# A small power on GpSimd behind every second indexed transfer of two feed-forward layers

## The chip, the cores and the metric
One core of a Trainium2 chip runs the whole program in one launch. The metric is the device time of that launch in microseconds (us). A core has five engines with instruction queues of their own: TensorE (matmuls, "PE" in the profile, its weight loads "PEld"), VectorE ("DVE"), ScalarE ("ACT"), GpSimd ("POOL") and SyncE ("SP", here a queue for transfers only). They run side by side and meet at semaphores.

## The reference
Three layers follow each other on 4096 tokens of 256 numbers. The first and the third are the same feed-forward layer, a mixture of 16 experts of which each token takes 4, plus a shared expert; the second is a state-space mixing layer ("attention" here). The changed lines belong to the feed-forward layers.

```python
def _moe_forward(x, ...):
    tidx, tw = _route(x, router_weight, e_bias)
    h = jax.nn.silu(x @ gate_w) * (x @ up_w)
    yo = h @ down_w
    routed = sum over the 4 chosen experts of tw * yo
    return routed + shared

x = x + 0.5 * _L0_ffn_ref(_layernorm(x), ...)
x = x + _L0_attn_ref(_layernorm(x), ...)
x = x + 0.5 * _L0_ffn_ref(_layernorm(x), ...)
```

## The kernel before
`ffn_stage` is built twice, for the first layer (`fresh`, "first stage" below) and for the third ("second stage"); `attn_stage` stands between. The work of the feed-forward layer runs in these steps.

- The tokens are normalized into `xn`, 32 blocks of 128 tokens, and the router gives each token four experts. VectorE turns the choices into row numbers, `rows[g]`: four per token, in a buffer `xg` in HBM whose rows are sorted by expert. The blocks are cut into three groups of 12, 12 and 8 (`GB`).
- GpSimd *scatters*: `scatter(g, b)` issues four indexed transfers, one for each of the four choices, that write the 128 rows of block `b` into `xg`. `scatter_group(g)` does this for all blocks of a group, after a wait for VectorE's rows of that group. Between the first blocks of group 0 it also computes `rstd_of(t)`, a power that the normalizing of later tiles needs.
- SyncE loads the sorted rows back in quads of four tiles (`load_quad`); the first load of a group waits until the group's scatters have landed (`scattered[g]`). TensorE goes over pairs of tiles (`gate_up`, `turn_h`, `down`), in slots written out by `Slots`; ScalarE copies each result into one of four buffers `yo` (`take_y`), and SyncE stores them to `yg` in HBM (`store_y`). SyncE's queue holds `load_quad` and `store_y` in one order: `store_y(n)`, and behind each even `n` a load. `take_y` waits until an earlier store has freed its buffer, and `down` waits for `take_y`.
- GpSimd *fetches*: `gather_group(g)` waits until all rows that the group can need are stored, and then issues four indexed transfers for each block, from `yg` into one of four buffers of `gbuf` (`GBUF`). From the fifth block on, a block first waits for the combine that frees its buffer.
- VectorE *combines*: `combine(g, b)` adds the four fetched rows of each token with their weights to `xin` (line 844). The combines of groups 0 and 1 stand in VectorE's order at fixed slots, one for each 1.6 slots of TensorE's pairs, between the gates (`gate`, line 820) and the copies (`take_hT`, line 828) that TensorE waits for. Those of group 2 come last, in the first stage between instructions of the attention's start and in the second at the program's end.

`rest()` computes one power on 128 partitions, of a constant one and a constant -0.5, into its own number of `idle`. No instruction reads `idle`, and no semaphore counts it. In the scatters a rest stands ahead of every second block of group 0 but the first, and ahead of every block but the first in groups 1 and 2 (`REST_SCATTER`); in the fetches there is none (`REST_GATHER`).

At the end of group 1's fetches and among those of group 2, the first stage's GpSimd hands over to the attention's GpSimd code (`next(other, None)`), which computes, among others, `at_rstd` (line 1479), a power that VectorE's normalizing `at_xn` waits for.

Of the kernel before, what the change touches and what calls it, by code (L numbers as in the profile page):

```python
# [8 lines left out]
P = 128  # L9
# [11 lines left out]
NB = TOK // P  # L21
# [14 lines left out]
XQ = 4  # L36
YO = 4
GBUF = 4
REST_SCATTER = (2, 1, 1)
REST_GATHER = (0, 0, 0)  # L40
PIECES_W = [(0, SH), (SH, SH + 6), (SH + 6, SH + 11), (SH + 11, NU)]
FIRST_NORMALIZE = {("route", 5): 3, ("both", 6): 4, ("both", 8): 5, ("shared", 2): 6, ("shared", 3): 7}
SECOND_NORMALIZE = {("route", 1): 2, ("shared", 2): 3, ("both", 6): 4, ("both", 8): 5, ("route", 10): 6, ("shared", 4): 7}
# [161 lines left out]
def ffn_stage(nc, whole, consts, label, base, banks, src, dst, scratch, w, shared_sems, nth, spots=None):  # L205
# [4 lines left out]
    def sb(name, shape, dt=F32):  # L210
        return places.put(name, shape, dt, spots and spots[name])
# [59 lines left out]
    bias = sb("bias", [P, E])  # L271
    later = sb("later", [P, GROUPS])
    half_neg = sb("half_neg", [P, SUB])
    idle = sb("idle", [P, 2 * NB])
    bn = sb("bn", [P, SUB, 6])
    mv = sb("mv", [P, NT, SUB, 2])
    var = sb("var", [P, NT, SUB])
# [160 lines left out]
    def gpsimd(pool, other):  # L438
        G = nc.gpsimd
        pool.wait_ge(consts["ready"], consts["count"])  # L440
        G.memset(half_neg[:], -0.5).then_inc(init_done, 1)
        G.memset(seg_long[:], 1.0).then_inc(init_done, 1)
        G.memset(seg_short[:], 1.0).then_inc(init_done, 1)
        G.memset(sign[:], 1.0).then_inc(init_done, 1)
        pool.wait_ge(init_done, 4)
        if fresh:
            G.memset(blank, 0.0).then_inc(init_done, 1)
        G.memset(seg_long[:, :, 0:1], 0.0).then_inc(init_done, 1)
        G.memset(seg_short[:, :, 0:1], 0.0).then_inc(init_done, 1)
        G.memset(sign[:, E - 1::E], 1.0 - E).then_inc(init_done, 1)  # L450
        pool.wait_ge(init_done, 7 + fresh)

        yield

        def rstd_of(t):
            pool.wait_ge(var_ready, t + 1)
            G.tensor_tensor(rstd[:, t], var[:, t], half_neg[:], ALU.pow).then_inc(rstd_ready, 1)

        rests = [0]

        def rest():

            G.tensor_tensor(idle[:, rests[0]:rests[0] + 1], ones_m[:, 0:1], half_neg[:, 0:1], ALU.pow)
            rests[0] += 1

        def scatter(g, b):
            if REST_SCATTER[g] and b and b % REST_SCATTER[g] == 0:
                rest()
            for k in range(4):
                G.indirect_dma_start(xg[0:USED[g] * P, :], bass.IndirectOffsetOnAxis(ap=rows[g][:, b, k:k + 1], axis=0),  # L470
                                     xn[:, SUB * TILE0[g] + b, :], None, bounds_check=USED[g] * P - 1,
                                     oob_is_err=False).then_inc(scattered[g], 16)

        def scatter_group(g):
            pool.wait_ge(rows_ready, g + 1)
            if fresh:
                pool.wait_ge(filled[g], 16 * (FILL[g + 1] - FILL[g]))
            for b in range(GB[g]):
                scatter(g, b)
                if fresh and g == 0 and b < 4:  # L480
                    rstd_of(4 + b)
                if not fresh and g == 0 and b in (1, 2, 4, 6):
                    rstd_of({1: 4, 2: 5, 4: 6, 6: 7}[b])

        def gather_group(g):
            upto = USED[g] // 2
            for s in range(YO):
                pool.wait_ge(yo_stored[s], 16 * len(range(s, upto, YO)))
            for b in range(GB[g]):
                n = SUB * TILE0[g] + b  # L490
                if n >= GBUF:
                    pool.wait_ge(combined, n - GBUF + 1)
                if REST_GATHER[g] and b and b % REST_GATHER[g] == 0:
                    rest()
                for k in range(4):
                    G.indirect_dma_start(gbuf[:, n % GBUF, k, :], None, yg[0:USED[g] * P, :],  # L496
                                         bass.IndirectOffsetOnAxis(ap=rows[g][:, b, k:k + 1], axis=0),
                                         bounds_check=USED[g] * P - 1,
                                         oob_is_err=False).then_inc(gathered[n % GBUF], 16)
                if g == NG - 1 and b in (2, 3, 4):  # L500
                    next(other, None)

        if fresh:
            for t in range(4):
                rstd_of(t)
        else:
            for t in range(4):
                rstd_of(t)
                yield

        next(other, None)
        scatter_group(0)
        next(other, None)
        scatter_group(1)
        scatter_group(2)
        next(other, None)
        gather_group(0)
        gather_group(1)
        next(other, None)
        gather_group(2)  # L520

    def scalar(act, other):
# [506 lines left out]
    def tensor(pe, other):  # L1029
# [124 lines left out]
        for s, slot in enumerate(SLOTS.slots):  # L1154
# [40 lines left out]
            if slot.last and (kind, n) in LAST[1:]:  # L1195
                next(other, None)

    return dict(sync=sync, gpsimd=gpsimd, scalar=scalar, vector=vector, tensor=tensor, places=places,
                stored=stored, yo_stored=yo_stored, part_out=part_out)

# [1116 lines left out]
def program(nc, x, in_proj, out_proj, conv_w, conv_b, ln_w, ln_b, A, A_pairs, gate_up, down, router, e_bias, out):  # L2317
# [8 lines left out]
    with ExitStack() as whole:  # L2326
# [23 lines left out]
        for r in range(PER):  # L2350
# [6 lines left out]
        base = (nc.sbuf_base + 31) // 32 * 32  # L2357
        banks = [whole.enter_context(nc.psum_tensor(f"ps{i}", [P, 2, TILE], F32)) for i in range(4)]
        f1 = ffn_stage(nc, whole, consts, "f1", base, banks, x, x1, rows, ffn_w, shared_sems, 0)
        at = attn_stage(nc, whole, consts, "at", f1, banks, x1, x2,  # L2360
                        dict(x_rows=scratch("x_rows", [DI, P]), bc_rows=scratch("bc_rows", [2, P, 2, TILE])), attn_w,
                        [s for name, s in shared_sems.items() if not name.startswith(("scattered", "gathered"))])
        f2 = ffn_stage(nc, whole, consts, "f2", base, banks, x2, out, rows, ffn_w, shared_sems, 1,
                       second_spots(f1["places"].of, at["places"].of))

# [76 lines left out]
```

## Time and profile before

| What | Value |
|---|---|
| median of 3 runs | 1474.24 us (1471.83 to 1475.95) |
| profiled execution | 1473.67 us, its span 1471.9 us |
| TensorE matmul busy | 1281.0 us, 87% of the span |
| VectorE busy | 895.1 us, 61% |
| ScalarE busy | 626.2 us, 43% |
| GpSimd busy | 957.1 us, 65%, 1002 instructions |
| mean granted clock of TensorE | 0.945 of full speed |

The busy times are sums over three layers. The first feed-forward layer takes about the first 480 us of the span, the attention lies between it and some 1000 us, and the third layer is the rest. The chain of waits, which the profile follows back from the last instruction, has TensorE in 47% of the span, VectorE in 17%, GpSimd in 12%, and "issue" (time in which an engine waited for nothing that the profile shows) in 13%.

### The profile page before, as it was taken

The numbers are of one execution on the slowest core, as the hardware profiler recorded it, in microseconds if no ns is written. First come the engines' busy times: TensorE is split into PE (matmuls) and PEld (weight loads), VectorE is DVE, ScalarE is ACT, GpSimd is POOL, SyncE is SP. The second block draws the span as 40 slices with busy tenths as digits, with TensorE's granted clock in tenths as the row PEclk, the third lists the DMA queues.
The fourth block names the chain that finished last, engine by engine and source line by source line (L and its number), as shares of the span: only waits on it lengthen the run. The fifth ranks groups of instructions, "written<-read, shape, count | busy, mean of one in ns | idle before, by whom it ended". The sixth has DMA issues, their size and how long they took to land.

```text
span 1471.9 us, 23048 instructions
## 1 busy us (share of the span) xinstructions
PE 1281.0 (87%) x6904; PEld 1104.0 (75%) x6904; DVE 895.1 (61%) x2190; ACT 626.2 (43%) x1088; POOL 957.1 (65%) x1002
## 2 busy tenths in 40 slices
PE   5797979999977599999999999996988399999990
PEld 5695868888865478888888887785877288888880
DVE  5765722354637997878878887767557312354553
ACT  2153324444424456666556566561342034444330
POOL 3577872374748497887978879531757780374766
PEclk9798999999988999999999999998979799999995
DMA  9974476587744200000001000204434375587753
GB/s 358 402 264 165 158 259 206 189 282 240 243 147 169 80 20 29 30 30 15 30 16 43 29 0 30 80 30 161 183 129 165 98 249 177 194 268 253 233 171 113
DMA packets 86917, 218.41 MB, mean 148 GB/s; under 512 B 16272, under 2 KB 28560, under 8 KB 85904
## 3 DMA queue, kind: packets, MB, share of 16 engines
q1 hardware_dynamic: 62224, 149.82, 28.6%
q0 software_dynamic: 24576, 67.14, 14.3%
q8 instruction: 60, 0.98, 0.3%
q14 instruction: 57, 0.47, 0.1%
HBM read 109.43 MB, written 107.48 MB: 147 GB/s over the span
## 4 chain that ended last, share of the span: by engine, by line
PE 47%; DVE 17%; issue 13%; POOL 12%; DMA 6%; ACT 3%; POOLq 0%; DVEq 0%; SPq 0%; ACTq 0%; another core or an unknown queue 0%
PE ps L1083 9%; PE ps L1117 7%; POOL xg L470 6%; PE ps L1088 5%; POOL f_gbuf L496 4%; PE ps L1051 4%; DMA f_gbuf<-yg,f_rows 4%; DVE at_xs L1855 4%; PE ps L2055 3%; PE ps L2057 3%; PE ps L2056 3%; PE ps L2116 3%; DVE f_xin L844 2%; PE ps L1067 2%; DMA yg<-f_yo 1%
## 5 line engine op out<-in xcount | busy, mean ns | idle before, releaser
L496 POOL DMA_INDIRECT f_gbuf<-yg,f_rows x256 | 268.4, 1048 | 229.7 <-DMA yg<-f_yo 153.9
L470 POOL DMA_INDIRECT xg<-f_xn,f_rows x256 | 253.6, 991 | 128.3 <-issue 70.7
L1083 PE MATMUL ps<-f_wgu,f_xT 128*128 x1248 | 298.4, 383 | 1.1 <-DVE f_hT L824 1.1
L1083 PEld LDWEIGHTS ps<-f_wgu,f_xT 128*128 128x128 f32 x1248 | 227.8, 193 | 26.0 <-issue 1.3
L820 DVE TENSOR_TENSOR f_h<-ps,f_sg 128x256 f32<-128x256 f32 x156 | 66.0, 423 | 268.6 <-ACT f_sg L548 268.0
L1117 PE MATMUL ps<-f_wd,f_hT 128*128 x624 | 164.9, 388 | 49.2 <-ACT f_yo L557 32.4
L548 ACT ACTIVATE f_sg<-ps 128x256 f32<-128x256 f32 x156 | 59.8, 383 | 315.1 <-PE ps L1083 315.1
L1117 PEld LDWEIGHTS ps<-f_wd,f_hT 128*128 128x128 f32 x624 | 118.5, 193 | 71.0 <-issue 55.6
L844 DVE SCALAR_TENSOR_TENSOR f_xin<-f_gbuf,f_w,f_xin 128x256 f32<-128x256 f32 x256 | 128.2, 501 | 70.0 <-DMA f_gbuf<-yg,f_rows 63.1
L1088 PE MATMUL ps<-f_xT,f_wgu_sh 128*128 128x256 f32 x512 | 131.9, 412 | 22.0 <-DVE f_hT L824 22.0
L1855 DVE SCALAR_TENSOR_TENSOR at_xs<-at_raw,at_taps,at_xs 128x512 f32<-128x512 f32 x136 | 136.1, 1003 | 7.0 <-POOL at_xs L1506 4.3
L535 ACT COPY f_xT<-ps 128x512 f32<-128x512 f32 x212 | 123.2, 581 | 38.7 <-PE ps L1051 21.1
L1088 PEld LDWEIGHTS ps<-f_xT,f_wgu_sh 128*128 128x128 f32 x512 | 104.0, 210 | 37.8 <-issue 23.1
L557 ACT COPY f_yo<-ps 128x512 f32<-128x512 f32 x156 | 94.3, 605 | 41.6 <-DMA yg<-f_yo 41.6
L2116 PE MATMUL ps<-at_wout,at_ynT_hi 128*128 128x256 f32 x512 | 97.9, 292 | 5.3 <-DVE at_ynT_lo L1864 5.2
L1051 PE MATMUL ps<-ident,f_xq 128*128 128x128 f32 x624 | 96.1, 278 | 7.3 <-DVE f_words L796 3.7
L1505 POOL TENSOR_SCALAR at_tap<-at_raw,at_taps 128x512 f32<-128x512 f32 x56 | 93.2, 1664 | 5.6
L2116 PEld LDWEIGHTS ps<-at_wout,at_ynT_hi 128*128 128x128 f32 x512 | 81.1, 195 | 11.2 <-DVE at_ynT_lo L1864 8.3
L551 ACT ACTIVATE f_sg<-ps 128x256 f32<-128x256 f32 x64 | 24.4, 383 | 146.4 <-PE ps L1088 146.3
L1051 PEld LDWEIGHTS ps<-ident,f_xq 128*128 128x128 f32 x624 | 74.8, 143 | 10.2 <-issue 5.2
L1548 POOL TENSOR_TENSOR at_S_split<-at_S,at_S_split 64x1024 fp32r<-64x1024 f32 x31 | 74.2, 2394 | 10.7 <-ACT at_S_split L1741 10.5
L1506 POOL TENSOR_TENSOR at_xs<-at_xs,at_tap 128x512 f32<-128x512 f32 x56 | 75.9, 1356 | 4.7
(258 smaller groups left out, 2693.7 us busy)
## 6 DMA issues: line engine op xcount, KB each, us to landing
f_xq<-xg SPq DMA_DIRECT2D x78, 512.0 KB, 4.5
yg<-f_yo SPq DMA_DIRECT2D x156, 256.0 KB, 4.1
xg<-f_gbuf SPq DMA_DIRECT2D x39, 512.0 KB, 16.4
f_wgu<-in_gate_up SPq DMA_DIRECT2D x4, 1280.0 KB, 15.5
f_xin<-in_x SPq DMA_DIRECT2D x8, 512.0 KB, 7.1
xg<-f_xn,f_rows POOLq DMA_INDIRECT x256
f_gbuf<-yg,f_rows POOLq DMA_INDIRECT x256, 3.9
x<-f_xin SPq DMA_DIRECT2D x8, 512.0 KB, 3.9
```

The costliest lines, as they stand in the source:

```text
L470: G.indirect_dma_start(xg[0:USED[g] * P, :], bass.IndirectOffsetOnAxis(ap=rows[g][:, b, k:k + 1], axis=0), xn[:, SUB * TILE0[g] + b, :], N ...
L496: G.indirect_dma_start(gbuf[:, n % GBUF, k, :], None, yg[0:USED[g] * P, :], bass.IndirectOffsetOnAxis(ap=rows[g][:, b, k:k + 1], axis=0), ...
L535: A.copy(xT[:, k % 2], turned(k)).then_inc(xT_ready, 1)
L557: A.copy(yo[:, n % YO, :], y_ps[:, yy % 2]).then_inc(y_out, 1)
L844: ins = V.scalar_tensor_tensor(out=xin[:, n // SUB, n % SUB, :], in0=gbuf[:, n % GBUF, k, :], scalar=w4[g][:, b, k:k + 1], in1=xin[:, n // ...
L1051: last = T.transpose(turned(k)[:, c:c + P], of[s][:, d * P:(d + 1) * P], ident[:])
L1083: last = T.matmul(gu_ps[:, j % 2, s * 2 * P:(s + 1) * 2 * P], x_of(k, s, d), weight(wgu[:, :, d, :], experts[s]), start=(d == 0), stop=(d ...
L1088: last = T.matmul(gu_ps[:, j % 2, half * 2 * P:(half + 1) * 2 * P], wgu_sh[:, experts[0], d, half * P:(half + 1) * P], xT[:, k % 2, 2 * d ...
L1117: last = T.matmul(y_ps[:, yy % 2, s * D:(s + 1) * D], hT[:, i % 4, s * P:(s + 1) * P], weight(wd if kind == "routed" else wd_sh, experts[i ...
L1505: link(G.tensor_scalar(tap0[:], raw[:, j % 2, 0:TILE], taps[:, j, 0:1], None, ALU.mult))
L1855: ins = V.scalar_tensor_tensor(out=acc, in0=raw[:, j % 2, k:k + TILE], scalar=taps[:, j, k:k + 1], in1=acc, op0=ALU.mult, op1=ALU.add)
L2116: nc.tensor.matmul(xu_ps[:, 0, 0:D], ynT_hi[:, j, :], wout[:, j, i, :], start=(j == 0 and i == 0), stop=False)
```

## The change
The tables `REST_SCATTER` and `REST_GATHER` go. Both loops over the four transfers of a block now call `rest()` behind the second and behind the fourth, in all groups. `idle` grows from 64 to 128 numbers per partition.

```diff
-REST_SCATTER = (2, 1, 1)
-REST_GATHER = (0, 0, 0)
+RESTS = 4 * NB
...
-    idle = sb("idle", [P, 2 * NB])
+    idle = sb("idle", [P, RESTS])
...
         def scatter(g, b):
-            if REST_SCATTER[g] and b and b % REST_SCATTER[g] == 0:
-                rest()
             for k in range(4):
                 G.indirect_dma_start(xg[0:USED[g] * P, :], ...
                                      oob_is_err=False).then_inc(scattered[g], 16)
+                if k % 2:
+                    rest()
...
                 if n >= GBUF:
                     pool.wait_ge(combined, n - GBUF + 1)
-                if REST_GATHER[g] and b and b % REST_GATHER[g] == 0:
-                    rest()
                 for k in range(4):
                     G.indirect_dma_start(gbuf[:, n % GBUF, k, :], None, yg[0:USED[g] * P, :],
...
                                          oob_is_err=False).then_inc(gathered[n % GBUF], 16)
+                    if k % 2:
+                        rest()
```

On GpSimd, where the scatters of group 0 (`f_rows_150`) end and those of group 1 (`f_rows_151`) begin in the first stage, this stood before:

```order
L470 DMA xg<-f_xn,f_rows_150 8192x256 x8
L1512 TENSOR_SCALAR at_rate<-at_rate 128x1
L470 DMA xg<-f_xn,f_rows_151 14336x256 x4
L463 TENSOR_TENSOR f_idle<-ones,f_half_neg 128x1
L470 DMA xg<-f_xn,f_rows_151 14336x256 x4
```

and this now (the line numbers have moved by up to three):

```order
L467 DMA xg<-f_xn,f_rows_150 8192x256 x2
L462 TENSOR_TENSOR f_idle<-ones,f_half_neg 128x1
L1511 TENSOR_SCALAR at_rate<-at_rate 128x1
L467 DMA xg<-f_xn,f_rows_151 14336x256 x2
L462 TENSOR_TENSOR f_idle<-ones,f_half_neg 128x1
L467 DMA xg<-f_xn,f_rows_151 14336x256 x2
```

Two transfers now go out between two rests, in both groups alike, and a rest also stands behind the last transfer of a group. On GpSimd, at the fetches of groups 0 to 2 (`f_rows_150` to `f_rows_152`) in the first stage, where the attention's at_rstd stands behind group 1's, before:

```order
L496 DMA f_gbuf<-yg,f_rows_150 128x256 x48
L496 DMA f_gbuf<-yg,f_rows_151 128x256 x48
L1520 MEMSET at_raw 128x3 x2
L1521 MEMSET at_m_full 128x512
L1479 TENSOR_TENSOR at_rstd<-at_var,at_half_neg 128x4
L496 DMA f_gbuf<-yg,f_rows_152 128x256 x12
```

and the end of group 1's now:

```order
L493 DMA f_gbuf<-yg,f_rows_151 128x256 x2
L462 TENSOR_TENSOR f_idle<-ones,f_half_neg 128x1
L1519 MEMSET at_raw 128x3 x2
L1520 MEMSET at_m_full 128x512
L1478 TENSOR_TENSOR at_rstd<-at_var,at_half_neg 128x4
L493 DMA f_gbuf<-yg,f_rows_152 128x256 x2
L462 TENSOR_TENSOR f_idle<-ones,f_half_neg 128x1
```

Runs of 48 fetches are now 24 pairs with a rest behind each, and at_rstd stands behind the last of them. The other engines keep their order.

## Rows read from the trace of the kernel before

**Rows 1.** The page's groups of instructions: GpSimd's fetches and scatters.
```profile
L496 POOL DMA_INDIRECT f_gbuf<-yg,f_rows x256 | 268.4, 1048 | 229.7 <-DMA yg<-f_yo 153.9
L470 POOL DMA_INDIRECT xg<-f_xn,f_rows x256 | 253.6, 991 | 128.3 <-issue 70.7
```

**Rows 2.** Groups by shape, of GpSimd: the power in `rest()`.
```profile
L463 POOL TENSOR_TENSOR f_idle<-ones,f_half_neg 128x1 f32<-128x1 f32 x46 | 27.7, 603 | 0.4
```

**Rows 3.** Chain of waits, first stage: start us, us, what.
```profile
187.39 3.36 DMA xg<-f_xn,f_rows
190.76 0.32 SPq L378
```

**Rows 4.** Timeline of TensorE: start, us, what, [idle before and who ended it].
```profile
196.39 2.07 PE L1117 MATMUL ps<-f_wd,f_hT 128*128 x4 [7.15 <-ACT f_yo L557]
...
319.47 1.13 PE L1117 MATMUL ps<-f_wd,f_hT 128*128 x4 [0.36 <-DVE f_hT L828]
...
1180.68 2.07 PE L1117 MATMUL ps<-f_wd,f_hT 128*128 x4 [25.30 <-ACT f_yo L557]
```

**Rows 5.** Timeline of VectorE, combines and the attention's normalizing.
```profile
316.62 2.05 DVE L844 SCALAR_TENSOR_TENSOR f_xin<-f_gbuf,f_w,f_xin 128x256 f32<-128x256 f32 x4 [2.79 <-DMA f_gbuf<-yg,f_rows]
...
346.36 2.05 DVE L844 SCALAR_TENSOR_TENSOR f_xin<-f_gbuf,f_w,f_xin 128x256 f32<-128x256 f32 x4 [2.43 <-DMA f_gbuf<-yg,f_rows]
...
423.02 1.38 DVE L1820 TENSOR_SCALAR at_xn<-at_x_ln,at_mv,at_rstd 128x256 f32<-128x256 f32 x4 [12.28 <-POOL at_rstd L1479]
...
1341.57 2.04 DVE L844 SCALAR_TENSOR_TENSOR f_xin<-f_gbuf,f_w,f_xin 128x256 f32<-128x256 f32 x4 [2.30 <-DMA f_gbuf<-yg,f_rows]
```

**Rows 6.** Timeline of GpSimd, fetches and the attention's start.
```profile
421.93 1.05 POOL L1479 TENSOR_TENSOR at_rstd<-at_var,at_half_neg 128x4 f32<-128x4 f32 x1
...
473.43 2.49 POOL L1484 TENSOR_TENSOR at_g<-at_bc,at_tab 128x512 f32<-128x512 f32 x2
...
497.51 1.27 POOL L1490 TENSOR_TENSOR at_m_lo<-at_m_full,at_m_hi 128x512 fp32r<-128x512 f32 x1 [4.18 <-ACT at_m_hi L1639]
505.92 0.19 POOL L1503 TENSOR_TENSOR at_raw<-at_carry,at_zeros 128x3 f32<-128x3 f32 x1 [7.14 <-ACT at_xs L1647]
...
1422.73 1.00 POOL L496 DMA_INDIRECT f_gbuf<-yg,f_rows  x1 [5.31 <-DMA yg<-f_yo]
...
1463.46 1.00 POOL L496 DMA_INDIRECT f_gbuf<-yg,f_rows  x1 [0.30 <-issue]
```

**Rows 7.** Timeline of GpSimd, scatters.
```profile
75.65 1.04 POOL L457 TENSOR_TENSOR f_rstd<-f_var,f_half_neg 128x4 f32<-128x4 f32 x1 [1.33 <-DVE f_var L637]
...
131.20 0.80 POOL L463 TENSOR_TENSOR f_idle<-ones,f_half_neg 128x1 f32<-128x1 f32 x1
...
160.49 1.04 POOL L470 DMA_INDIRECT xg<-f_xn,f_rows  x1 [0.19 <-issue]
161.84 0.97 POOL L470 DMA_INDIRECT xg<-f_xn,f_rows  x1 [0.30 <-issue]
...
164.38 0.98 POOL L470 DMA_INDIRECT xg<-f_xn,f_rows  x1 [0.31 <-issue]
165.36 0.59 POOL L463 TENSOR_TENSOR f_idle<-ones,f_half_neg 128x1 f32<-128x1 f32 x1
166.14 1.04 POOL L470 DMA_INDIRECT xg<-f_xn,f_rows  x1 [0.19 <-issue]
...
1106.30 0.97 POOL L470 DMA_INDIRECT xg<-f_xn,f_rows  x1 [12.80 <-DVE f_rows L771]
```

**Rows 8.** Chain of waits, the attention's start.
```profile
472.90 3.33 DVE f_xin L844
```

**Rows 9.** Source view of the fetches, 278 to 346 us and 1422 to 1470 us.
```profile
DMA to landing us min/median/max: 3.1/4.5/5.7
...
DMA to landing us min/median/max: 2.7/2.9/4.2
```

**Rows 10.** Chain of waits, two pairs of tiles one slot apart.
```profile
331.25 1.73 PE ps L1083 x8
334.50 1.73 PE ps L1083 x8
```

## The prediction
> **What bounds the kernel now.** I went from the groups of instructions to the chain of waits and then to the timelines of the engines on it. The groups show GpSimd's two costly lines, 256 scatters and 256 fetches at about 1 us each [rows 1]. The small power that the change multiplies, which I call a rest, stands 46 times at 603 ns in the scatters and nowhere in the fetches [rows 2]. So the question is at which places TensorE waits for GpSimd's next transfer. There are four kinds.
>
> First, the scatter of group 1. The chain runs along its last scatter at 187.39, its landing, and SyncE's load at 190.76 [rows 3]. That load stands in SyncE's queue ahead of the stores of results; ScalarE waits for those stores' buffers, TensorE for ScalarE: 7.15 us in the first stage and 25.30 in the second [rows 4]. The transfers of group 1 are not merely busy, their end releases TensorE.
>
> Second, the fetches of group 0. VectorE's combines stand in order among the gates that TensorE needs. When a combine waited 2.79 us for its fetch, TensorE stood still for 0.36, so VectorE has 2.79 - 0.36 = 2.43 us to spare; the last combine of the group waited 2.43 us, in the second stage 2.30 [rows 4, 5]. Nothing is left there: a fetch that is later by x makes TensorE later by x, or by x - 0.13.
>
> Third, behind group 1's fetches in the first stage GpSimd computes at_rstd at 421.93, and VectorE waited 12.28 us for it with gates queued behind [rows 5, 6]. Fourth, the tail: the last 32 fetches run from 1422.73 to 1463.46, one each 1.31 us, with nothing else to do [rows 6].
>
> **What a rest costs.** In a block of four scatters with one rest, the steps from 160.49 to 166.14 take 5.65 us; four without one would take 4 x (0.97 + 0.30), about 5.1. The rest leaves 0.78 us between two transfers (165.36 to 166.14) in place of 0.30, and the transfer behind it takes 1.04 in place of 0.97: 0.48 + 0.07 = 0.55 us [rows 7]. I take 0.55 for fetches too: they have the same gap of 0.30 and nearly the same length, 1.00 [rows 6], so this row is the nearest. The dear end is the longest rest, 0.80 instead of 0.59, hence 0.76 us. The cheap end is below nothing: if the transfer queue set the pace, a rest would fill time that issues would wait anyway (third rival).
>
> **The terms.** New is a rest behind each second transfer, 24 in a group of 12 blocks and 16 in the last group, and the old ones go.
> - First stage, scatters. Up to the last scatter of group 1 there are 24 + 23 rests for 5 + 11 before: 31 more, 17.05 us. One wait of 1.33 us before rstd goes, since GpSimd now comes to it later [rows 7]. 15.7 us. The first loads of group 0 come some 9 us later as well, but TensorE is still ready at its place of waiting ahead of the new release, so this lies beside it.
> - First stage, fetches of group 0. 23 rests precede the last fetch: 12.65 us, all exposed.
> - First stage, fetches of group 1. They begin when TensorE has made the rows they need, so the delay so far shifts them. 24 rests precede at_rstd: 13.2 us.
> - First stage, last group's fetches. 16 rests, 8.8 us, beside the start of the attention. GpSimd stands idle 4.18 and 7.14 us right behind them [rows 6], together more than 8.8, and that is the cover: I take 0. If it goes, at most 8.8 us come back.
> - Second stage, scatters. Group 0 gets 19 more rests, 10.45 us, but GpSimd stood idle for 12.80 us ahead of group 1, waiting for its rows [rows 7]. That hides it. Group 1 has 23 rests for 11: 12 x 0.55 = 6.6 us on TensorE's long wait.
> - Second stage, fetches of group 0: 12.65 - 0.13 = 12.5 us.
> - Second stage, fetches of group 1. The tenth combine is the last one ahead of the final routed result. 2 x 9 + 1 = 19 rests precede its fetch: 10.45 us; VectorE's margin could take 0 to 2.4 of it, I take 0.
> - Tail: 15 rests precede the last fetch, 8.25 us.
>
> The last group's scatters also end later, but their rows are loaded some 20 pairs of tiles after those of group 1, so they stay beside TensorE's work; 0. rstd for later tiles slips by 1 to 5 us in both stages, while what follows it still waits for TensorE's order; 0. The memory for the powers' results grows by 64 numbers; 0. Nothing waits on a rest, and its result is never read: it acts only by holding GpSimd's queue, with SyncE's loads and VectorE's combines behind it.
>
> The sum is 15.7 + 12.65 + 13.2 + 6.6 + 12.5 + 10.45 + 8.25 = 79.4 us, from 147 rests that lie on the path (31, 23, 24, 12, 23, 19, 15). The profiled execution took 1473.67 us, with a span of 1471.9, and the median of the runs is 1474.24: the same within 0.6. 1473.67 + 79.4 = 1553.0.
>
> **The rivals.** *Dearer rests beside combines.* Fetches overlap VectorE's combines, and the two can hold each other up: a combine that takes 0.5 us took 3.33 while GpSimd's at_g ran beside it [rows 6, 8]. If each of the 104 exposed fetch rests costs 0.76, that is 104 x 0.21 = 22 us more: 1575. Against it, a rest reads one number per partition, at_g 512.
> The Trainium skill (SBUF — State Buffer, "Who interferes with whom") says that a VectorE instruction with two SBUF inputs and a GpSimd instruction that reads SBUF use one read interface, and whichever comes second waits for the whole of the other. The combine's row agrees. By that rule a rest that meets a combine (2.05 us in some 6.3) waits half of 0.5: 104 x 0.33 x 0.25 = 8.6 us more, an estimate, 1562.
>
> *VectorE or TensorE has more room than I see.* If the fetches of group 0 in both stages and of group 1 in the second were covered, because transfers in a slower stream land sooner (2.9 us in the tail, 4.5 in the first group [rows 9]) and TensorE catches up between combines, then scatters, at_rstd and tail remain: 15.7 + 13.2 + 6.6 + 8.25 = 43.75, or 1517. Against it stands the spent margin [rows 5]: the code puts a combine in each 1.6 slots, a slot takes 3.25 us [rows 10], so they come each 5.2 us, as fast as four fetches at 1.30, and 6.3 us for four falls behind block by block. Sooner landing alone gives 1.6 us a group.
>
> *The transfers pace the queue: not slower.* Then GpSimd's issue is held by transfers that are still under way, the rests fall into that time, and a thinner stream lands sooner. The place is the fetches, whose sum of 268.4 us stands above 256 at the usual 1.00 [rows 1, 6]: 12.4 us given back, with 1.6 us of landing in three groups 4.8 more: 1473.67 - 17.2 = 1456. It decides if the transfer behind a rest comes out shorter by 0.55 or more. In the scatters it came out 0.07 longer [rows 7], which speaks against it.
>
> **How the numbers follow.** The forecast, every rest at about 0.55 and on the path as listed, gets 0.70 and reaches from 1538 (sooner landing and VectorE's margin given back) to 1565. Dearer rests get 0.13, covered fetches 0.10, the paced queue 0.05; 0.02 is left for the attention's start losing its cover on top. From 1520 to 1578 takes in the forecast with both bounds, most of the dear case and the upper half of the covered one, leaving out less than 0.2. About 0.3% is what a measurement can tell from no change, and only the paced queue comes near or beyond it: faster 0.05, same 0.02, slower 0.93.
>
> **What would show it.** Rests: 256 at 0.6 us, 5.65 + 0.55 = 6.2 us for a block of scatters and 6.3 for fetches. TensorE's wait for f_yo should grow from 7.2 us to between 14 and 23 in the first stage, and in the second stay between 23 and 32, ending 6.6 us later relative to group 1's rows. VectorE should wait for each combine's fetch, TensorE for VectorE in pieces of 1 to 2 us through both groups' fetches, and the tail should take 49 us from the first to the last fetch. I am wrong if the fetch behind a rest is shorter than 0.9 us, if TensorE has no waits for f_hT between the first fetch and the last combine of group 0, or if the attention's start shows new waits for GpSimd.

## The result, and the profile after

The changed kernel takes 1551.55 us (median of 8 runs, 1547.23 to 1556.94) against 1473.48 for the kernel before (8 runs, 1471.83 to 1475.95): 1.053 times as long, 95% interval 1.0514 to 1.0546, or 78.1 us more. The forecast was 1553.0. The profiled execution took 1547.55 us with a span of 1545.7; against the profiled 1473.67 before that is 73.9 more, so the sums below, which compare the two traces, add up to that and not to 78.1.

The page's groups of instructions of the changed kernel answer to [rows 1] and [rows 2]; behind the bar stand busy us, mean ns of one, and the idle time ahead with what ended it.

```profile
L493 POOL DMA_INDIRECT f_gbuf<-yg,f_rows x256 | 272.9, 1066 | 197.1 <-DMA yg<-f_yo 134.1
L467 POOL DMA_INDIRECT xg<-f_xn,f_rows x256 | 259.2, 1013 | 107.8 <-issue 61.6
...
L1116 PE MATMUL ps<-f_wd,f_hT 128*128 x624 | 168.8, 394 | 92.1 <-DVE f_hT L827 47.7
...
L843 DVE SCALAR_TENSOR_TENSOR f_xin<-f_gbuf,f_w,f_xin 128x256 f32<-128x256 f32 x256 | 129.8, 507 | 133.3 <-DMA f_gbuf<-yg,f_rows 126.5
...
L462 POOL TENSOR_TENSOR f_idle<-ones,f_half_neg 128x1 f32<-128x1 f32 x256 | 155.3, 607 | 4.4
```

The rests now number 256, at the length they had before (607 ns, before 603). GpSimd's transfers became longer by 18 and 22 ns in the mean. The increase shows on the two engines that wait: VectorE's idle time ahead of its combines, ended by a fetch, doubled from 63.1 to 126.5 us, and TensorE's ahead of the `down` matmuls, about half of it now ended by VectorE's `f_hT`, went from 49.2 to 92.1. These two lines were before:

```profile
L1117 PE MATMUL ps<-f_wd,f_hT 128*128 x624 | 164.9, 388 | 49.2 <-ACT f_yo L557 32.4
L844 DVE SCALAR_TENSOR_TENSOR f_xin<-f_gbuf,f_w,f_xin 128x256 f32<-128x256 f32 x256 | 128.2, 501 | 70.0 <-DMA f_gbuf<-yg,f_rows 63.1
```

The page's summary of the chain that ended last, by engine and by line:

```profile
PE 39%; POOL 28%; DVE 13%; issue 12%; DMA 4%; ACT 3%; POOLq 1%; DVEq 0%; SPq 0%; ACTq 0%; another core or an unknown queue 0%
POOL f_gbuf L493 11%; POOL xg L467 9%; PE ps L1082 7%; POOL f_idle L462 6%; PE ps L1116 5%; PE ps L1087 4%; PE ps L2054 4%; PE ps L2056 3%; PE ps L2055 3%; DVE at_xs L1854 3%; PE ps L1050 3%; PE ps L2115 3%; DMA f_gbuf<-yg,f_rows 2%; DVE f_xin L843 1%; PE ps L1066 1%
```

GpSimd's share went from 12% to 28% and TensorE's from 47% to 39%. The rests themselves, whose result no one reads, are 6% of the chain.

The same chain in pieces, in the first stage, at the end of group 1's scatters (start us, us, what); it answers to [rows 3].

```profile
201.29 0.58 POOL f_idle L462
...
203.39 2.43 DMA xg<-f_xn,f_rows
...
205.84 0.32 SPq L377
...
206.20 4.45 DMA yg<-f_yo
...
211.50 2.07 PE ps L1116 x4
```

It is the path of the kernel before, 16.0 us later: last scatter (187.39 then, 203.39 now), its landing, SyncE's load, a store behind it, and TensorE. Now a rest stands in it between the scatters.

TensorE's timeline answers to [rows 4]: start, us, what, and in brackets the idle time before it and who ended it.

```profile
211.50 2.07 PE L1116 MATMUL ps<-f_wd,f_hT 128*128 x4 [21.74 <-ACT f_yo L556]
...
322.61 1.13 PE L1116 MATMUL ps<-f_wd,f_hT 128*128 x4 [2.08 <-DVE f_hT L827]
...
342.39 1.12 PE L1116 MATMUL ps<-f_wd,f_hT 128*128 x4 [1.33 <-DVE f_hT L827]
...
357.15 2.07 PE L1116 MATMUL ps<-f_wd,f_hT 128*128 x4 [4.75 <-DVE f_hT L827]
...
1224.40 2.07 PE L1116 MATMUL ps<-f_wd,f_hT 128*128 x4 [22.71 <-ACT f_yo L556]
```

The wait behind the scatters tripled in the first stage (7.15 to 21.74) and hardly changed in the second (25.30 to 22.71), where TensorE itself came later to it (see the last point on the prediction). Through the fetches of group 0, where the longest wait of this kind was 0.36 us, there are now three of 1.33 to 4.75 us.

VectorE's timeline, a combine of group 0 and the normalizing behind at_rstd; it answers to [rows 5].

```profile
307.35 2.10 DVE L843 SCALAR_TENSOR_TENSOR f_xin<-f_gbuf,f_w,f_xin 128x256 f32<-128x256 f32 x4 [1.84 <-DMA f_gbuf<-yg,f_rows]
...
354.29 2.05 DVE L843 SCALAR_TENSOR_TENSOR f_xin<-f_gbuf,f_w,f_xin 128x256 f32<-128x256 f32 x4 [5.64 <-DMA f_gbuf<-yg,f_rows]
...
461.88 1.38 DVE L1819 TENSOR_SCALAR at_xn<-at_x_ln,at_mv,at_rstd 128x256 f32<-128x256 f32 x4 [15.90 <-POOL at_rstd L1478]
```

GpSimd's timeline answers to [rows 6] and [rows 7]: a pair of scatters, a pair of fetches, the end of group 1's fetches, the start of the second stage's group 1, and the first and the last fetch of the tail.

```profile
162.87 0.97 POOL L467 DMA_INDIRECT xg<-f_xn,f_rows  x1 [0.30 <-issue]
163.85 0.58 POOL L462 TENSOR_TENSOR f_idle<-ones,f_half_neg 128x1 f32<-128x1 f32 x1
164.62 1.04 POOL L467 DMA_INDIRECT xg<-f_xn,f_rows  x1 [0.18 <-issue]
...
307.21 1.01 POOL L493 DMA_INDIRECT f_gbuf<-yg,f_rows  x1 [0.30 <-issue]
308.25 0.58 POOL L462 TENSOR_TENSOR f_idle<-ones,f_half_neg 128x1 f32<-128x1 f32 x1
309.00 1.05 POOL L493 DMA_INDIRECT f_gbuf<-yg,f_rows  x1 [0.17 <-issue]
...
460.83 1.01 POOL L1478 TENSOR_TENSOR at_rstd<-at_var,at_half_neg 128x4 f32<-128x4 f32 x1
...
1142.97 1.04 POOL L467 DMA_INDIRECT xg<-f_xn,f_rows  x1 [1.54 <-DVE f_rows L770]
...
1488.08 1.05 POOL L493 DMA_INDIRECT f_gbuf<-yg,f_rows  x1 [2.89 <-issue]
...
1537.26 1.01 POOL L493 DMA_INDIRECT f_gbuf<-yg,f_rows  x1 [0.30 <-issue]
```

From a scatter to the next one behind a rest, 162.87 to 164.62, are 1.75 us; without a rest it was 0.97 + 0.30 = 1.27. The scatter behind is 1.04 instead of 0.97. In the fetches it is 307.21 to 309.00, 1.79, and 1.05 behind, in place of 1.31 and 1.00. That makes 0.55 and 0.53 us for a rest. Over a whole group it is a little less: group 0's fetches of the first stage take 74.49 us from the first to the last in place of 62.37, 12.12 for 23 rests or 0.53 each.

### The profile page after: what moved, and what is told of

It is laid out like the page before. It is cut to its first block, busy times and chain, and to the rows that moved or that the text cites. A ratio compares the mean times of both kernels' runs of the same rounds, so it can differ in the third digit from the quotient of the medians.

```text
span 1545.7 us, 23258 instructions
## 1 busy us (share of the span) xinstructions
PE 1293.1 (84%) x6904; PEld 1112.3 (72%) x6904; DVE 893.2 (58%) x2190; ACT 626.5 (41%) x1088; POOL 1094.0 (71%) x1212
## 4 chain that ended last, share of the span: by engine, by line
PE 39%; POOL 28%; DVE 13%; issue 12%; DMA 4%; ACT 3%; POOLq 1%; DVEq 0%; SPq 0%; ACTq 0%; another core or an unknown queue 0%
POOL f_gbuf L493 11%; POOL xg L467 9%; PE ps L1082 7%; POOL f_idle L462 6%; PE ps L1116 5%; PE ps L1087 4%; PE ps L2054 4%; PE ps L2056 3%; PE ps L2055 3%; DVE at_xs L1854 3%; PE ps L1050 3%; PE ps L2115 3%; DMA f_gbuf<-yg,f_rows 2%; DVE f_xin L843 1%; PE ps L1066 1%
## 5 line engine op out<-in xcount | busy, mean ns | idle before, releaser
L493 POOL DMA_INDIRECT f_gbuf<-yg,f_rows x256 | 272.9, 1066 | 197.1 <-DMA yg<-f_yo 134.1
L467 POOL DMA_INDIRECT xg<-f_xn,f_rows x256 | 259.2, 1013 | 107.8 <-issue 61.6
L1082 PE MATMUL ps<-f_wgu,f_xT 128*128 x1248 | 303.1, 387 | 0.0
L1082 PEld LDWEIGHTS ps<-f_wgu,f_xT 128*128 128x128 f32 x1248 | 231.1, 196 | 26.2
L1116 PE MATMUL ps<-f_wd,f_hT 128*128 x624 | 168.8, 394 | 92.1 <-DVE f_hT L827 47.7
L843 DVE SCALAR_TENSOR_TENSOR f_xin<-f_gbuf,f_w,f_xin 128x256 f32<-128x256 f32 x256 | 129.8, 507 | 133.3 <-DMA f_gbuf<-yg,f_rows 126.5
L462 POOL TENSOR_TENSOR f_idle<-ones,f_half_neg 128x1 f32<-128x1 f32 x256 | 155.3, 607 | 4.4
L2115 PEld LDWEIGHTS ps<-at_wout,at_ynT_hi 128*128 128x128 f32 x512 | 80.7, 194 | 10.9 <-DVE at_ynT_lo L1863 8.0
```

The costliest lines, as they stand in the source:

```text
L843: ins = V.scalar_tensor_tensor(out=xin[:, n // SUB, n % SUB, :], in0=gbuf[:, n % GBUF, k, :], scalar=w4[g][:, b, k:k + 1], in1=xin[:, n // ...
L1082: last = T.matmul(gu_ps[:, j % 2, s * 2 * P:(s + 1) * 2 * P], x_of(k, s, d), weight(wgu[:, :, d, :], experts[s]), start=(d == 0), stop=(d ...
L1116: last = T.matmul(y_ps[:, yy % 2, s * D:(s + 1) * D], hT[:, i % 4, s * P:(s + 1) * P], weight(wd if kind == "routed" else wd_sh, experts[i ...
L2115: nc.tensor.matmul(xu_ps[:, 0, 0:D], ynT_hi[:, j, :], wout[:, j, i, :], start=(j == 0 and i == 0), stop=False)
```

## The experiments

Three questions were open. Do the two halves of the change cost what their terms say? Is the price GpSimd's own time, or something that any instruction between two transfers does to the transfer queue? And are the places named as exposed exposed, and the place named as covered covered? All changes are given against the runs of the kernel before on the same chip (medians 1474.76 for the first four runs, 1473.29 for the rest).

### The two halves apart

The first kernel is the changed one without the rests in the fetches:

```diff
                                          oob_is_err=False).then_inc(gathered[n % GBUF], 16)
-                    if k % 2:
-                        rest()
```

> Rests behind every second scatter as in the change, none in the fetches. If each place costs by itself (theory): the scatter terms alone, read from the change's profile as 15.1 us in the first stage and 5.8 in the second, so about 1473.5 + 21 = 1494 (1489 to 1499), and TensorE's waits for f_hT in the fetches fall back to about 1 us per group. If the places cover each other (a later scatter is caught up in the fetches, or the fetches only wait because the scatters are late): clearly below 1485, or above 1505.

The second is the kernel before, its old rests left in the scatters, with the new ones in the fetches:

```diff
-    idle = sb("idle", [P, 2 * NB])
+    idle = sb("idle", [P, 4 * NB])
...
                                          oob_is_err=False).then_inc(gathered[n % GBUF], 16)
+                    if k % 2:
+                        rest()
```

> Rests behind every second fetch as in the change, scatters as before. If each place costs by itself: 12.0 + 11.8 + 10.9 + 10.3 + 8.5 = 53.5 us, so about 1527 to 1531, and together with the run of the scatter rests the two increases make the whole change's 78 within 5. If the fetches' rests are mostly covered by VectorE's and TensorE's room, as the rival said: 1473.5 + 13 + 8 = 1495 or less. If rests cost more beside combines: 1540 and above.

Measured: 1500.03 us for the scatters alone (ratio 1.0168, 1.0151 to 1.0185; 25.3 us more), and 1527.1 for the fetches alone (1.0356, 1.0338 to 1.0373; 52.3 more). Together 77.6, where the whole change costs 78.1: the two halves add up, so neither hides behind the other. The rival of covered fetches would have left the fetches in group 0 and in the second stage free; it is out. TensorE's timeline of the kernel with scatter rests alone, the wait behind group 1's scatters in the first stage and the longest one in group 0's fetches:

```profile
211.88 2.07 PE L1114 MATMUL ps<-f_wd,f_hT 128*128 x4 [20.34 <-ACT f_yo L554]
...
338.69 1.13 PE L1114 MATMUL ps<-f_wd,f_hT 128*128 x4 [0.67 <-DVE f_hT L825]
```

The same two places in the kernel with fetch rests alone:

```profile
195.39 2.07 PE L1119 MATMUL ps<-f_wd,f_hT 128*128 x4 [7.25 <-ACT f_yo L559]
...
342.21 2.07 PE L1119 MATMUL ps<-f_wd,f_hT 128*128 x4 [5.29 <-DVE f_hT L830]
```

Each wait grows with its own half of the change and with no other.

The scatters' 25.3 us are more than their two terms make (15.7 + 6.6 = 22.3) and more than the same scatters cost in the trace of the whole change (14.5 + 5.8, below). With 1500.03 the run also lies 1 us above what was expected of it. The excess lies in the second stage: in this kernel's trace the scatters held up the fetches by 9.3 us there. The rows of the second stage's group 1 let GpSimd start 83.9 us after group 0's first scatter here, 82.4 in the kernel before and 80.7 in the changed kernel, whose scatters are the same. So this place moves by some 3 us between executions, for a reason that was not looked for.

### No rests, and a cheaper instruction in their place

The third kernel is the changed one without its rests, and so also without the 46 of the kernel before:

```diff
-                if k % 2:
-                    rest()
...
-                    if k % 2:
-                        rest()
```

> No rest anywhere. If a rest only holds GpSimd's queue: the 46 rests of the kernel before go too, of which 11 in each stage stand on the path of group 1's scatters, 11 x 0.55 = 6 us each, in the first stage plus about 1 us of group 0's until group 1's rows become the bound: about 1473.5 - 13 = 1460 (1457 to 1464), faster than both kernels. If the rests of the kernel before do something useful (a thinner stream of scatters that lands sooner or leaves the loads room): no faster than 1471, and scatters that take longer than 1 us or land later.

The fourth has rests at all 256 places of the change, with a memset of the same number in place of the power:

```diff
-            G.tensor_tensor(idle[:, rests[0]:rests[0] + 1], ones_m[:, 0:1], half_neg[:, 0:1], ALU.pow)
+            G.memset(idle[:, rests[0]:rests[0] + 1], 0.0)
```

> At every place of the change a memset of one number per partition (about 0.1 us in other rows) in place of the power (0.6 us). If the price is the power's own time: the memset fits into the 0.30 us that lie between two transfers anyway, the price falls from 0.53 to some 0.05 to 0.1 us, and with some 174 of them on the path the time is 1460 + 9 to 17 = 1469 to 1477. If the price is the interruption (changing between transfers and an instruction on tensors): near the change's time, 1530 to 1550.

Measured: 1462.24 us without rests (ratio 0.9912, 0.9895 to 0.9929; 12.5 us less than the kernel before), and 1461.18 with 256 memsets (0.9898, 0.988 to 0.9915). The memsets cost nothing that can be measured, less than either end of what was expected. GpSimd's timeline of the kernel with memsets shows why, in the scatters and in the tail:

```profile
161.76 0.98 POOL L467 DMA_INDIRECT xg<-f_xn,f_rows  x1 [0.30 <-issue]
162.73 0.13 POOL L462 MEMSET f_idle<- 128x1 f32 x1
163.04 1.05 POOL L467 DMA_INDIRECT xg<-f_xn,f_rows  x1 [0.19 <-issue]
...
1423.64 1.00 POOL L493 DMA_INDIRECT f_gbuf<-yg,f_rows  x1 [0.30 <-issue]
1424.64 0.12 POOL L462 MEMSET f_idle<- 128x1 f32 x1
1424.94 1.00 POOL L493 DMA_INDIRECT f_gbuf<-yg,f_rows  x1 [0.19 <-issue]
```

Both kernels hold the larger `idle`, so its size is not what costs time. The kernel without rests, in the scatters and the tail:

```profile
161.27 0.98 POOL L467 DMA_INDIRECT xg<-f_xn,f_rows  x1 [0.30 <-issue]
162.55 0.98 POOL L467 DMA_INDIRECT xg<-f_xn,f_rows  x1 [0.30 <-issue]
...
1422.05 1.00 POOL L491 DMA_INDIRECT f_gbuf<-yg,f_rows  x1 [0.30 <-issue]
1423.35 1.00 POOL L491 DMA_INDIRECT f_gbuf<-yg,f_rows  x1 [0.30 <-issue]
```

Between two transfers GpSimd stands for 0.30 us. A memset of 0.12 takes the first part of that, 0.19 are left, and the next transfer starts as it would have: 1423.64 to 1424.94 is 1.30 us, as 1422.05 to 1423.35. By these two lengths, what an instruction costs here is its length above some 0.12 us, and what it adds to the transfer behind: for the power about 0.58 less 0.12, and 0.05. That an instruction stands between two transfers costs nothing; the time is the power's own. The rival of the paced queue had fallen with the time of the changed kernel already.

### Rests behind the last group's fetches alone

This is the kernel before, with the larger `idle` and new rests in the fetches of group 2 of both stages:

```diff
                                          oob_is_err=False).then_inc(gathered[n % GBUF], 16)
+                    if k % 2 and g == NG - 1:
+                        rest()
```

> Scatters as before, rests only behind the fetches of the last group of both stages. Theory: in the second stage's tail 15 rests are on the path, 8.5 us; in the first stage 16 rests, 8.8 us, are hidden by GpSimd's idle time at the attention's start, 0. About 1482 (1479 to 1485). If that cover is not real: both stages pay, 1473.5 + 17 = 1490.

Measured: 1483.69 us (ratio 1.0075, 1.0058 to 1.0091; 10.4 us more). The timeline of GpSimd: the first fetch of that group in the first stage, the first scatter of the second stage, and the last fetch.

```profile
438.43 1.07 POOL L496 DMA_INDIRECT f_gbuf<-yg,f_rows  x1 [16.58 <-DMA yg<-f_yo]
...
1022.54 1.14 POOL L470 DMA_INDIRECT xg<-f_xn,f_rows  x1 [21.31 <-DVE f_rows L773]
...
1472.49 1.00 POOL L496 DMA_INDIRECT f_gbuf<-yg,f_rows  x1 [0.30 <-issue]
```

In the kernel before the first two stand at 439.87 and 1023.94: 584.1 us apart in both kernels, though the fetches between them took 61.8 us instead of 52.3. The 16 rests in the first stage are covered by the attention's start, as the prediction took it; in the changed kernel GpSimd's idle times of 4.18 and 7.14 us [rows 6] have shrunk to none and 1.41, so little of the cover is left. The same 16 in the second stage stand at the end of the program: its 32 fetches take 49.14 us instead of 40.73, 8.4 more. The rest came up ahead of the second stage's fetches, where the code is that of the kernel before.

### The changed kernel with later combines in group 0

The prediction held the fetches of group 0 to be exposed because VectorE's combines come as fast as four fetches without a rest, and have no margin. Then combines that begin four slots later should hide the rests of that group, with nothing else changed.

```diff
-        return self.of_pair(USED[g] // 2 - 1) + DOWN_ROUTED + COMBINE + 8 * b // 5
+        return self.of_pair(USED[g] // 2 - 1) + DOWN_ROUTED + COMBINE + (4 if g == 0 else 0) + 8 * b // 5
```

> The change with all its rests, but VectorE's combines of group 0 come four slots (13 us) later in both stages. If the fetch rests of group 0 cost because VectorE waits for a fetch with TensorE's gates behind it: those waits vanish there, and with them most of 12.0 + 10.9 us; TensorE waits under 1 us for f_hT between the first and the last fetch of group 0: about 1551.5 - 23 = 1529 (1526 to 1535). If TensorE is slow there for another reason (transfers, clock), the time stays within 1545 to 1555.

Measured: 1531.61 us (ratio to the kernel before 1.0397, 1.0379 to 1.0414), 19.9 less than the changed kernel (16.3 between the two profiled executions). The chain of this kernel, towards the end of group 0's fetches:

```profile
361.61 1.73 PE ps L1082 x8
...
364.86 1.73 PE ps L1082 x8
...
368.10 1.74 PE ps L1082 x8
```

It runs along TensorE, one slot each 3.25 us [rows 10]; no wait of TensorE for `f_hT` over 0.3 us is left between the first fetch of group 0 (293.67) and that of group 1 (373.81). Group 1's fetches start 10.35 us earlier than in the changed kernel, and by the second stage's group 1 the gain is 16.6. From the first fetch of group 0 to that of group 1 it is 80.1 us in the first stage and 80.9 in the second, where the changed kernel took 91.2 and 90.3 and the kernel before 79.2 and 79.4: of the 12.0 and 10.9 us that group 0's rests had cost, 0.9 and 1.5 are left. So they cost time almost only by the slots of the combines; group 1's, whose slots did not move, still cost theirs. The later slots were not tried in the kernel before; there TensorE waits for `f_hT` in these two stretches for 0.36 and 0.78 us in all, so they had little to give back.

### A version faster than both

Two things were open to gain: the 46 rests of the kernel before, and VectorE's wait for at_rstd, which GpSimd computes only behind all of group 1's fetches [rows 5, 6]. This kernel has no rests and hands over to the attention behind block 8 of group 1's fetches instead of behind block 11.

```diff
-                if g == NG - 1 and b in (2, 3, 4):
+                if g == NG - 1 and b in (2, 3, 4) or g == 1 and b == 8:
                     next(other, None)
...
         gather_group(1)
-        next(other, None)
```

> No rest anywhere, and the attention's first at_rstd stands behind the ninth block of group 1's fetches in place of behind the twelfth. If VectorE's wait for at_rstd is set by GpSimd's queue: it shrinks by the 15 us of three blocks of fetches, TensorE's wait of 10 us in front of the attention mostly goes, and the time is 7 to 10 us below the kernel without rests, 1450 to 1454. If another wait takes its place at once (the last combines, which then still wait for the last fetches): within 3 us of the kernel without rests.

Measured: 1449.02 us (ratio to the kernel before 0.9828, 0.9812 to 0.9845), 24.3 less than the kernel before, where the one without rests is 12.5 less, and 1 us below what was expected. The second half, some 12 us, is about the wait for at_rstd, which was 12.36 us in the kernel without rests. VectorE's timeline shows the normalizing there, and then in this kernel, without a wait ahead of it:

```profile
416.20 1.38 DVE L1815 TENSOR_SCALAR at_xn<-at_x_ln,at_mv,at_rstd 128x256 f32<-128x256 f32 x4 [12.36 <-POOL at_rstd L1474]
...
405.25 1.37 DVE L1814 TENSOR_SCALAR at_xn<-at_x_ln,at_mv,at_rstd 128x256 f32<-128x256 f32 x4
```

GpSimd's shows the power with the next fetch right behind it:

```profile
400.39 1.05 POOL L1473 TENSOR_TENSOR at_rstd<-at_var,at_half_neg 128x4 f32<-128x4 f32 x1
401.64 1.08 POOL L491 DMA_INDIRECT f_gbuf<-yg,f_rows  x1 [0.19 <-issue]
```

A rest of double length was not tried.

## Why the prediction was right

The table takes one instruction on GpSimd as the mark of each place, in both traces; "added" is what its delay grew by since the mark ahead of it.

| Mark | before | after | later by | added | term |
|---|---|---|---|---|---|
| first fetch of group 0, first stage | 278.44 | 292.96 | 14.5 | 14.5 (scatters) | 15.7 |
| first fetch of group 1 | 357.65 | 384.16 | 26.5 | 12.0 (group 0) | 12.65 |
| first fetch of group 2 | 439.87 | 478.21 | 38.3 | 11.8 (group 1, at_rstd) | 13.2 |
| first scatter, second stage | 1023.94 | 1062.29 | 38.4 | 0.0 (last group) | 0 |
| first fetch of group 0, second stage | 1273.40 | 1317.54 | 44.1 | 5.8 (scatters) | 6.6 |
| first fetch of group 1 | 1352.80 | 1407.82 | 55.0 | 10.9 (group 0) | 12.5 |
| first fetch of group 2 | 1422.73 | 1488.08 | 65.4 | 10.3 (group 1) | 10.45 |
| last fetch | 1463.46 | 1537.26 | 73.8 | 8.45 (tail) | 8.25 |

Every term is there, at its place, and the last group's, set at zero, is zero. The sum was 79.4, the traces give 73.8 (the span grew by 73.8 too), and the medians of the runs 78.1. That the forecast lies within 1.5 us of the median is in part luck: in the traces all terms but the tail's and the zero are smaller than forecast, and the profiled execution was among the fastest of the changed kernel (1547.23 to 1556.94); where the others took longer, no trace shows.

- **The price of a rest.** 0.55 us was taken from the scatters, and it holds at 0.51 to 0.56. The fetches of groups 0 and 1 in both stages come out at 0.51 to 0.53 (from the first to the last issue they grew by 11.78 to 12.19 us, for 23 rests), the tail at 8.45 / 15 = 0.56. This is about 0.6 us of each fetch term.
- **The scatters.** TensorE's wait for `f_yo` ended 15.1 us later (196.39 to 211.50). The cover in the second stage was counted right: GpSimd's wait ahead of group 1 shrank from 12.80 to 1.54 us and was not used up. Of these 11.3 us some 9.6 are the added rests, forecast at 10.45, and 1.7 come of group 1's rows, which were ready sooner in that execution (80.7 us after group 0's first scatter, 82.4 before).
- **Group 0's fetches.** The waits of TensorE came as forecast in kind, but as a few larger pieces (2.08, 1.33, 4.75) rather than pieces of 1 to 2 us. That the term came out at 12.0 and 10.9 rather than 12.65 and 12.5 may have one more reason beside the price: in the first stage the fetches landed in 3.9 us (median) against the 4.5 of [rows 9]. Of the 1.6 us a group that the prediction gave to this at most, that is 0.6.
- **at_rstd.** 460.83 against 421.93 [rows 6] is 38.9 us later. VectorE's wait for it went from 12.28 to 15.90 only, since the gates ahead of it came late as well; the term was the largest miss of the first stage (13.2, measured 11.8).
- **The rivals.** Dearer rests beside combines exist, but cost little. VectorE's timeline, a combine of four instructions, and GpSimd's, a rest that began 0.04 us behind it:

```profile
358.77 2.06 DVE L843 SCALAR_TENSOR_TENSOR f_xin<-f_gbuf,f_w,f_xin 128x256 f32<-128x256 f32 x4 [1.10 <-DMA f_gbuf<-yg,f_rows]
...
358.81 0.87 POOL L462 TENSOR_TENSOR f_idle<-ones,f_half_neg 128x1 f32<-128x1 f32 x1
```

  The combine's first instruction ran for 0.50 us, and the rest took 0.87 in place of 0.58: it ended 0.42 us behind that instruction. This holds through the trace. Where a rest begins inside such an instruction, of a combine or of the attention's `at_xs`, more than 0.03 us behind its start, it ends some 0.42 us behind that instruction's end or takes its own 0.58, whichever is later; this gives the length of 127 of the 128 rests among the fetches within 0.05 us. The rest at 308.25, inside the combine that began at 307.35, takes 0.58, since the instruction that it met had only 0.11 us to go. The rule of the Trainium skill (SBUF — State Buffer, "Who interferes with whom"), by which the second of a VectorE instruction with two SBUF inputs and a GpSimd instruction that reads SBUF waits for the whole of the other, agrees with these rests. In the prediction's row of a combine beside at_g [rows 6, 8] the waiting shows, but not the order: by its stamps the combine came first (472.90, at_g 473.43). The price is small. Of the 112 rests among the fetches of groups 0 and 1 and the tail, 32 begin inside an instruction of a combine, and 11 are longer for it, 0.70 to 0.88 us, 2.2 us in all, where the prediction's estimate by the rule was 8.6 and its dear case 22. The paced queue and the covered fetches are settled by the experiments; of the latter the mechanism exists, and needed the four slots.
- **Wait of the second stage.** "Between 23 and 32" for TensorE's second wait for `f_yo` was 22.71, just outside. Counted from group 0's first scatter, the wait ended 5.4 us later than before but began 8.0 us later, since TensorE had already waited longer for the loads behind group 0's scatters, before and after:

```profile
1098.43 1.12 PE L1051 MATMUL ps<-ident,f_xq 128*128 128x128 f32 x4 [3.33 <-DMA f_xq<-xg]
...
1145.62 1.12 PE L1050 MATMUL ps<-ident,f_xq 128*128 128x128 f32 x4 [13.97 <-DMA f_xq<-xg]
```

  So group 0's added rests in the second stage do hold TensorE up; they cost no time because it then waits for group 1 in any case, as the prediction said of the first stage's first loads. Had group 1's rows not come 1.7 us sooner, the wait would have been about 24.4, inside the range.

## What to carry to other kernels

Price an instruction put between transfers on their issuing engine from a place in the trace where one already stands, as the whole step from one issue to the next, and count only those places whose last transfer ends a wait: here 147 of the 210 that were added. Whether such a place is exposed depends on the consumer's schedule as much as on the issuer: combines four slots later took back 19.9 us without touching the rests. And an instruction whose result nobody reads is the first thing to take out: 46 of them had cost this kernel 12.5 us.

## What was not expected of the hardware

- A GpSimd instruction of 0.12 us between two indexed transfers is free: the 0.30 us between them shrink to 0.19 and the next transfer starts at the same time (1.30 us from issue to issue, with and without it). 256 of them changed the time by nothing measurable (1461.18 against 1462.24).
- Four `down` matmuls took 2.07 us behind the wait of 4.75 at 357.15, and 1.13 behind the shorter waits at 322.61 and 342.39. The granted clock from 357.1 to 361.5 us was 0.50, its lower level of 1.2 GHz. Over group 0's fetches of the second stage it was 0.95 (1317 to 1392 us), and 1.00 in the kernel before (1273 to 1336 us), where TensorE hardly waited. So a part of the delay lies behind the waits: between the first fetches of groups 0 and 1 in the first stage TensorE's waits for `f_hT` grew by 7.8 us (0.36 to 8.16), and it was busy for 83.0 us in place of 78.9 with as many matmuls, which together make the 12.0 of the table. The sum needed no term of its own for this, since its terms count by how much the fetches come later.
